# Last stage of a fused attention and mixture-of-experts kernel: up products in four banks, the next group's transposition ahead of the third up product, down products later in groups of 2

### What does this kernel compute?

```python
# x: (16, 256, 128) after attention and experts; w1: 128 x 512, w2: 512 x 128
h = _layernorm(x, axis=-1) * (1 + cb) + sb
h = jax.nn.gelu(jnp.einsum('bse,eh->bsh', h, w1) + b1, approximate=False)
x = x + gb * (jnp.einsum('bsh,he->bse', h, w2) + b2)
```

### What does the change do?

Each of the four up products of a group gets a PSUM bank of its own (2, 3, 1 and 6) where they took turns in banks 2 and 3. TensorE transposes the next group ahead of the third up product, and ScalarE modulates it ahead of the third gelu. Where the group before has two tiles, its down products come behind the second and the third up product, one each, where they came behind the first and the second. Where it has four tiles, they stay where they were.

```diff
+UP_BANK = (2, 3, 1, 6)
...
                     act.wait_ge(up2_mm, 4 * g + k + 1)
-                    act.activation(hid2[:, q, k, 0:n], ps[:, 2 + k % 2, 0:n], ACT.Gelu,
+                    act.activation(hid2[:, q, k, 0:n], ps[:, UP_BANK[k], 0:n], ACT.Gelu,
                                    bias=vec[:, V_FB1 + k:V_FB1 + k + 1]).then_inc(gelu2_ok, 1)
...
-                    if k == 2 and g != len(FFN) - 1:
+                    if k == 1 and g != len(FFN) - 1:
                         modulated(g + 1, 1 - q)
...
             def up2(g, q, k):
                 if k == 0:
                     pe.wait_ge(hT_ok, batches(g).stop)
-                wait(pe, gelu2_ok, 4 * g + k - 1)
+                wait(pe, gelu2_ok, 4 * (g - 1) + k + 1)
+                if g == 0 and UP_BANK[k] in (1, 6):
+                    pe.wait_ge(head_step, 2 if UP_BANK[k] == 1 else 4)
                 n = FFN[g][1] * P
-                pe.matmul(ps[:, 2 + k % 2, 0:n], f1[:, P * k:P * k + P], hT[:, q, 0:n], start=True, stop=True).then_inc(up2_mm, 1)
+                pe.matmul(ps[:, UP_BANK[k], 0:n], f1[:, P * k:P * k + P], hT[:, q, 0:n], start=True, stop=True).then_inc(up2_mm, 1)
...
             for g in range(len(FFN)):
                 q = g % 2
-                for k, tiles in enumerate(((0,), (1, 2), (3,), ())):
-                    up2(g, q, k)
+                last = FFN[g - 1][1] if g else 0
+                for k, tiles in enumerate(((0,), (1, 2), (3,), ()) if last == 4 else ((), (0,), (1,), ())):
                     if k == 2 and g != len(FFN) - 1:
                         transpose_group(g + 1)
-                    if g != 0:
-                        for t in tiles:
-                            if t < FFN[g - 1][1]:
-                                down2(g - 1, 1 - q, t)
+                    up2(g, q, k)
+                    for t in tiles if last else ():
+                        down2(g - 1, 1 - q, t)
```

### What does the profiler show before the change?

The page is one execution under the profiler, slowest core; times in us unless marked ns, Lnnn a source line. Parts: engine busy times, 40 slices in busy tenths (PEclk is TensorE's granted clock), DMA queues, the critical chain, the costliest instruction groups (busy, mean ns, idle before and its releaser), DMA issues.

```text
span 334.1 us, 5970 instructions
## 1 busy us (share of the span) xinstructions
PE 278.0 (83%) x1705; PEld 206.5 (62%) x1705; DVE 229.2 (69%) x831; ACT 175.7 (53%) x523; POOL 154.9 (46%) x165
## 2 busy tenths in 40 slices
PE   2497879999999999952009999999999898999994
PEld 1064556676666666641006878888879686667774
DVE  3989959898998989873006455566576889854543
ACT  3456647877878787533004434433430468766551
POOL 2222030668686767667730056645575635332000
PEclk9969979999999999985557999999999899999999
DMA  7879952433333321011133144433313442420011
GB/s 237 244 166 222 247 154 100 155 120 115 111 123 118 126 100 43 32 41 50 49 105 96 32 144 143 136 106 99 110 42 102 127 147 79 126 66 31 31 34 63
DMA packets 41564, 36.52 MB, mean 109 GB/s; under 512 B 3576, under 2 KB 37129, under 8 KB 41532
## 3 DMA queue, kind: packets, MB, share of 16 engines
q1 hardware_dynamic: 33932, 27.50, 28.8%
q0 software_dynamic: 3328, 6.54, 5.8%
q10 hardware_dynamic: 4272, 2.10, 2.0%
HBM read 20.55 MB, written 15.99 MB: 109 GB/s over the span
## 4 chain that ended last, share of the span: by engine, by line
PE 63%; DVE 13%; issue 8%; POOL 6%; DMA 4%; ACT 3%; SPq 0%; POOLq 0%; DVEq 0%; ACTq 0%
PE ps L1311 10%; PE ps L1323 9%; PE ps L1382 9%; PE ps L1374 8%; PE ps L1156 5%; POOL slots L469 4%; PE ps L1206 3%; PE ps L1289 3%; PE ps L1150 3%; DMA xs<-slots 2%; PE ps L1239 2%; DVE qab L923 2%; PE ps L1165 2%; PE ps L1166 2%; PE ps L1299 1%
## 5 line engine op out<-in xcount | busy, mean ns | idle before, releaser
L469 POOL DMA_INDIRECT slots<-xa,row_u x64 | 64.5, 1008 | 28.4 <-issue 15.1
L533 POOL DMA_INDIRECT pairs<-ys,slot_tok x40 | 41.9, 1048 | 48.6 <-issue 29.6
L650 ACT ACTIVATE hid<-ps,bcol 128x384 f32<-128x384 f32 x64 | 30.4, 524 | 63.9 <-PE ps L1311 63.5
L1323 PEld LDWEIGHTS ps<-w,hid 128*128 128x128 f32 x320 | 39.7, 192 | 2.3 <-issue 1.0
L1323 PE MATMUL ps<-w,hid 128*128 128x128 f32 x320 | 40.0, 275 | 0.7 <-issue 0.7
L1311 PE MATMUL ps<-xeT,w 128*128 128x256 f32 (+1 forms) x128 | 40.0, 442 | 0.4 <-DVE xeT L970 0.4
L1374 PE MATMUL ps<-hT,f 128*128 128x256 f32 (+1 forms) x88 | 35.7, 504 | 2.7 <-ACT hT L669 2.5
L1382 PEld LDWEIGHTS ps<-f,hid 128*128 128x128 f32 x256 | 31.9, 192 | 8.5 <-ACT hid L683 5.3
L683 ACT ACTIVATE hid<-ps,vec 128x256 f32<-128x256 f32 (+1 forms) x44 | 24.9, 569 | 22.1 <-PE ps L1374 21.5
L1382 PE MATMUL ps<-f,hid 128*128 128x128 f32 x256 | 33.5, 277 | 1.0 <-ACT hid L683 0.9
L956 DVE TENSOR_SCALAR xs<-xs 128x128 f32<-128x128 f32 x40 | 8.6, 292 | 32.1 <-DMA xs<-slots 32.1
(11 more groups left out here) (166 smaller groups left out, 612.9 us busy)
## 6 DMA issues: line engine op xcount, KB each, us to landing
w<-in_w SPq DMA_DIRECT2D x16, 256.0 KB, 4.1
pairs<-res SPq DMA_DIRECT2D x8, 512.0 KB, 4.1
slots<-empty SPq DMA_DIRECT2D x8, 330.0 KB, 7.8
xs<-slots SPq DMA_DIRECT2D x8, 330.0 KB, 3.8
ac<-pairs SPq DMA_DIRECT2D x5, 512.0 KB, 3.9
x<-in_x SPq DMA_DIRECT2D x4, 512.0 KB, 7.3
rows<-mod_rows SPq DMA_DIRECT2D x14, 128.0 KB, 3.3
ac<-pairs SPq DMA_DIRECT2D x6, 256.0 KB, 3.0
```

The lines of the kernel that those rows point to most:

```text
L469: pool.indirect_dma_start(slot_d[:, :], bass.IndirectOffsetOnAxis(row_u[:, t, k:k + 1], 0), xa[:, t, :], None, bounds_check=SLOTS - 1, oob ...
L533: pool.indirect_dma_start(pair_d[:, :], bass.IndirectOffsetOnAxis(slot_tok[q][:, t:t + 1], 0), ys[q][:, t, :], None, bounds_check=TOPK * T ...
L650: act.activation(hid[:, q, k, a:b], ps[:, 2 + 2 * (k % 2) + i, 0:b - a], ACT.Gelu, bias=bcol[:, q, k:k + 1]).then_inc(gelu_ok, 1)
L1323: ins = pe.matmul(ps[:, 6 + i, at:at + P], hid[:, q, k, P * t:P * t + P], w2[:, q, k, :], start=(k == 0), stop=(k == HB - 1))
```

### How fast was the old version?

| | |
|---|---|
| median of three, lowest and highest (us) | 335.73, 335.14 to 336.31 |
| the profiled execution, own time (us) | 336.0 |
| its span (us) | 334.1 |
| TensorE busy over the span | 83% |
| VectorE busy | 69% |
| ScalarE busy | 53% |
| GpSimd busy | 46% |
| first up product of the last stage (us from the start) | 263.28 |

### Faster or slower?

Change in run time: +0.64%.

The changed kernel took 337.52 us (median of 21 executions), the kernel before 335.17 us (21 executions beside them). The ratio is 1.0064, with a 95% interval of 1.0041 to 1.0087: slower by about 2.1 us (0.0064 of 335.17). The medians themselves lie 2.35 us apart; the ratio is taken over fast executions alone, and one of the changed kernel's was a slow one.

The account below looks back on a forecast made before the run. TensorE, busy throughout 294.68 to 317.80 us, was taken to bound the middle, leaving the outcome to the groups of two before it and the last group. Loss 1.0, gain 0.3: +0.7 us, giving 336.4 us, range 335.2 to 337.6.

Parts of the forecast that it names:

- within 0.3%: Whole kernel: time within 0.3% of the kernel before, chance 0.53.
- slower by over 0.3%: Whole kernel: more than 0.3% slower than the kernel before, chance 0.34.
- From 294.68 us on TensorE is full and nothing changes there.: Middle of the last stage, 294.68 to 317.80 us: TensorE busy for all 23.12 us, so four banks give nothing.
- Around the first group of four the normalised rows come too late for an early transposition, and work stands behind it.: First group of four: TensorE about 1 us too soon, 3.05 us behind; ends 287.8, not 287.40; group ahead loses about 0.4.
- The later down products let VectorE begin later: 0.2 us.: Before the middle: later down products delay VectorE's results and the next shift follows them, a loss of 0.2 us.
- The first groups gain something, which the same wait takes back.: First groups of the last stage: an unsized gain, taken back by the same wait for rows normalised late.
- Loss by the middle about 1.0 us.: Last stage up to its middle: the losses there come to about 1.0 us.
- The last group gains 0.3 us.: Last group: the second up product fills part of TensorE's 0.48 us wait for gelu, a gain of 0.3 us.

### Why was the prediction right in its direction and too small in size?

Forecast were 336.4 us, +0.7 us over the kernel before; measured were 337.52 us against 335.17, a ratio of 1.0064 with an interval of 1.0041 to 1.0087, about +2.1 us. The time lay just inside the range, but by luck: the forecast set out from 335.73 us, and the same ratio on that figure gives 337.9 us, outside it. The likeliest outcome had been "within 0.3%"; "slower by over 0.3%" had been given a third of the chances only.

In what follows an up product is one of TensorE's four products of a group, a down product the one that it makes for each tile afterwards, and the shift the small VectorE operation that ScalarE's normalising of a group waits for.

The main cause, stated outright: the change puts two moves together that each cost nothing that the times show. It transposes the next group early, and it makes the down products of groups of two tiles later. With the down products alone put back, the kernel ran at 1.0003 of the time before, and in its trace the last stage took 68.10 us, where the kernel before took 68.55 and the changed one 70.24. With transposition and modulation alone put back it ran at 1.0005 (interval 0.9983 to 1.0027). With both, the down product stands behind the transposition, VectorE's result needs the down product, the next shift follows the result in VectorE's order, the normalised rows need the shift, and the next transposition needs those rows. TensorE then waits in this ring: 4.4 us for normalised rows where it had waited 2.5 us for modulated ones up to the first down product of group 4, and VectorE waits 4.3 us for down products, not 1.0.

Point by point:

- *From 294.68 us on TensorE is full and nothing changes there.* Right. The stretch of 23.12 us is busy throughout in both traces.
- *Around the first group of four the normalised rows come too late for an early transposition, and work stands behind it.* Right in its mechanism: TensorE waited 1.1 us at the transposition of group 5, as forecast (about 1 us), and 2.1 us at that of group 4, where about as much had been forecast. But the early transposition alone costs nothing on the whole. With the same early transposition and the down products early, TensorE waited 0.9 us for normalised rows and the stage was 0.45 us shorter than before in its trace.
- *The later down products let VectorE begin later: 0.2 us.* This is the step that failed, and the 0.2 us had been put on it without a row. The term was mis-sized by more than ten times: with the same 3.4 us at half clock, and with the early transposition in place, the late down products cost 2.54 us up to the first down product of group 4. Two kernels that had them late in one half of the rounds each split it: 0.92 us from the rounds of groups 1 and 2 and 1.72 us from those of groups 3 and 4. The normalised rows of groups 4 and 5 were taken at their old times. Those of group 4 came 0.97 us later after the stage's first up product (16.88 us against 15.91), because VectorE waited 2.3 us, not 1.0, for its first down product and every later step follows in its fixed order. Those of group 5 came 1.66 us later (22.99 us against 21.33): the turn between the two transpositions added the rest, as the shift that these rows need stands behind the late down product.
- *The first groups gain something, which the same wait takes back.* Half right. The early transposition, with the banks, does gain 0.62 us up to the first down product of group 4 when the down products stay early (24.62 us against 25.24). In the changed kernel the late down products lose it and more.
- *Loss by the middle about 1.0 us.* It was 1.92 us.
- *The last group gains 0.3 us.* Right: 0.23 us from the first down product of group 4 to the end, and 0.21 us between two kernels that differed in the down products alone.

In the traces the sum is +1.92 - 0.23 = +1.69 us. By the times it is about 2.1 us, within their interval. What lies between the two may be a matter of the clock. The mean granted clock over the whole kernel is on record for timed executions. Of the changed kernel's 21, 13 had 0.939 or more and took 336.95 us in the median, 1.8 us over the 335.17 of the kernel before; the other 8, at 0.935 or less, took 339.48. In seven further ones, four at the higher clock took 337.70 us and three at the lower 339.61, where the kernel before beside them took 336.04 (19 above 0.935) and 336.39 (9 below). So at the higher clock the loss is 1.7 to 1.8 us, as in the traces, and the low clock goes with about 2 us more in the changed kernel. That this extra comes from the new order is not shown: with the four banks alone, three executions at the lower clock took 2.2 us more than seven at the higher. One trace of the changed kernel shows such an execution: the granted clock fell to half again, behind the idle time of about 2 us at the transposition of group 4, and its last stage took 72.57 us, 2.33 more. Two other traces had an idle time of 2.1 us there and kept the full clock. The split at 0.935 was made with the times in view, and the mean is over all stages.

Also left open: whether late down products with the old transposition cost something when the clock is at half at the stage's start, as in most traces here. The one trace of the kernel with this order had the full clock there; its ten timed executions show no loss (interval 0.9983 to 1.0027).

### What carries over to other kernels?

Where engines work through fixed orders, moving an instruction earlier on one and another later on the same one can close a ring over several engines; follow the moved instruction's consumer through that engine's own order back to the mover before you give it a price. Two moves that are free each can cost together, so time each alone and both together. In a pipeline with groups of different sizes, read each round's slack by itself: here the rounds behind a group of four, with their down products in place, bore the early transposition at no loss, and the rounds behind a group of two, with both moves, did not.

### What did the runs show of the hardware?

A VectorE operation with both inputs in SBUF took about 1 us longer where a GpSimd addition that reads SBUF ran beside it. The gain product of two tiles took 0.42 us in most rounds and 1.36 us (from 280.93) under an addition of 1.26 us on GpSimd (from 280.74); in the kernel before, the tiny shift of 128x4 took 1.23 us instead of 0.16 at the same place. So a later result need not add its whole delay: here the gain product took over a delay that the shift had had. The Trainium skill, SBUF — State Buffer, section Who interferes with whom, states that a VectorE instruction with two SBUF inputs contends with a GpSimd instruction that reads SBUF; the trace agrees, 1.36 against 0.42 us.

TensorE's granted clock fell to half at the start of the stage in six of the eight traces of the two kernels and their variants and stayed full in the other two, with the same order of work ahead of the stage. Windows of the changed kernel's first trace:

```profile
262.52:263.52 1.00, 0.13 (x1) 0.00 (x0) 0.93 (x4) 1.00 (x4) 0.00 (x0) 0.90 0.53 131
263.52:266.92 3.40, 3.31 (x10) 2.72 (x11) 2.49 (x11) 1.94 (x6) 1.39 (x2) 0.53 0.58 200
```

TensorE was busy for 0.13 of 1.00 us before the clock fell, then worked at 0.53 for 3.40 us. The two traces of the same changed kernel differ: 3.4 us at half clock in one, 10.3 in the other, and 2.33 us in the stage's length. The Trainium skill, TensorE: Matmul & The Clock Gate, section What's actually happening, states that the same kernel shows different numbers of slow matmuls from run to run; the two traces agree.
